# Residual additions moved from VectorE to GpSimd, between its powers, in three flows of a mixture / scan kernel

## The chip, the cores and the metric

The kernel runs on 1 core of one Trainium2 chip. The metric is the device time of one execution in microseconds; runs are compared by their median.

## The reference

Input is x of 8 batches x 512 tokens x 128 channels. Four layers follow each other, each in the same frame, `x = x + layernorm(layer(layernorm(x)))`:

```python
x = x + _layernorm(_L0_attn_ref(_layernorm(x), ...))   # a memory network, recurrent over chunks of 64 tokens
x = x + _layernorm(_L0_ffn_ref(_layernorm(x), ...))    # a mixture: top 2 of 8 experts, and a shared expert
x = x + _layernorm(_L1_attn_ref(_layernorm(x), ...))   # a state-space scan, 16 states, over the tokens
x = x + _layernorm(_L1_ffn_ref(_layernorm(x), ...))    # a second mixture: layernorm, router, top 2 of 8 experts
```

`_layernorm(x)` is `(x - mean) / sqrt(var + 1e-5)` over the 128 channels. What matters here is the seam between two layers: the output of a layer ("branch") is normalized, added to the residual x, and the new x is normalized for the next layer.

## The kernel before

All 4096 tokens stay on the chip: `xres` is [128 partitions, 32 tiles, 128 channels], and one batch is four tiles, 128x512 float32. The stages are: preparation, the recurrence of the memory, its output, first mixture (shared expert, scatter of rows sorted by expert, expert tiles, gather), scan, second mixture. Semaphores order the engines; each engine's program runs in the order in which it is written.

**A flow** is the seam behind a layer. There are three that the change touches: "memory" (behind the memory network, before routing), "mixture" (behind the first mixture's gather, before the scan's projections) and "scan" (behind the scan, before the second routing). The fourth seam, at the end of the kernel, has its own code. A flow goes over steps s = 0, 1, ...; a batch is in several phases at once:

- VectorE (`flow_vector`), step s: `finish(s)` completes the branch of batch s (memory: `bn_stats` of it, and at s = 0 and 4 the gating of a group of four batches; mixture: the weighted sum of two gathered rows and `bn_stats`; scan: nothing), `moments(s)` of the branch (`bn_aggr`, mean and variance, L165 to L171, which signals `var_ready`). Then for batch s-1: it waits for `normed`, adds the normalized branch to `xres` (L845), `bn_stats` of the new `xres` (L157), `moments` again ("fresh"; with `twice` it also makes `var2`, the variance of a layernorm of a layernorm, L173). Then `follow(s-2)`: pieces of the next layer. `vdo` makes VectorE wait for its own instruction.
- GpSimd (`flow_gpsimd`), step s: `rsqrts` of the branch of batch s, then `rsqrts` of the fresh moments of batch s-1. `rsqrts` waits for `var_ready`, raises the variance to the power -0.5 (L186), multiplies the shift (L190), with `twice` both again, and signals `rstd_ready`. VectorE gives `var_ready` in that same order.
- ScalarE (`flow_scalar`), step s: waits for `rstd_ready` of branch s-1 and normalizes its four tiles in place (`layer_norm`, L870, signals `normed`), then `follow`: normalizes `xres` of batch s-2 for the next layer (L870, or L1496 before the scan).

GpSimd's steps are called from two places. `scatter_gpsimd` runs all steps of the memory and scan flow ahead of its indirect DMAs (L1078); in the second mixture the last step, s = 8, comes after the two scatters of tile 0. `gather_gpsimd` runs the mixture's flow between the gathers (L1091): the steps 0 to 6 after the tiles 1, 4, 7, 10, 12, 14 and 16 of the second half (`AHEAD`), the steps 7 and 8 after them.

TensorE transposes the rows of a batch for the router (L968) and multiplies them by it (L976). The second mixture's follow has VectorE multiply and add layernorm gains on each batch's rows (L1718, L1719), and, in step 7, place the first half of the tokens (ranks and row numbers) for the scatter.

Two more semaphores are touched: `xxp_zero`, raised by VectorE's memset (L1408) at the start of the scan's preparation and awaited by ScalarE, and `pick_ready`, raised by the next instruction of VectorE (L1409, a cast) and awaited by TensorE at the start of the scan.

Of the kernel before, what the change touches and what calls it, by code (L numbers as in the profile page):

```python
# [15 lines left out]
ALU = mybir.AluOpType  # L16
# [4 lines left out]
BATCH, SEQ, H = 8, 512, 128  # L21
TOKENS = BATCH * SEQ
TILES = TOKENS // P
TPB = SEQ // P
# [61 lines left out]
def build(nc, x_d, packed_d, up0_d, down0_d, up1_d, down1_d, out_d):  # L86
    ctx = ExitStack()
    with ctx:
# [3 lines left out]
        def sem(name):  # L92
            return ctx.enter_context(nc.semaphore(name))


        xres = sb("xres", [P, TILES, H])
# [45 lines left out]
        def sg(name):  # L142
            if name not in S:
                S[name] = sem(name)
            return S[name]
# [4 lines left out]
        def vdo(v, i):  # L150

            i.then_inc(v_step, cv.one())
            v.wait_ge(v_step, cv.now)
# [637 lines left out]
        o_all = tiles(big[2])  # L791
# [40 lines left out]
        def flow_vector(v, name, src, finish, twice, follow, lag, eps=None):  # L832


            branch, fresh = {}, {}
            for s in range(BATCH + 2 + lag):
                if s < BATCH:
                    finish(s)
                    branch[s] = moments(v, s * TPB, (s + 1) * TPB, eps=eps)
                if 0 <= s - 1 < BATCH:  # L840
                    b = s - 1
                    four = slice(b * TPB, (b + 1) * TPB)
                    n_normed[0] += 1
                    v.wait_ge(sg("normed"), n_normed[0])
                    vdo(v, nc.vector.tensor_tensor(xres[:, four, :], xres[:, four, :], src[:, four, :], ALU.add))  # L845
                    stats(v, xres, b)
                    fresh[b] = moments(v, b * TPB, (b + 1) * TPB, twice)
                if s >= 2:
                    follow(s - 2)
            asked_of[name] = (branch, fresh)  # L850

        n_normed = [0]
# [18 lines left out]
                                         scale=by[:, t:t + 1])  # L871
            return i

        def flow_gpsimd(s, twice):

            for lag, both in ((0, False), (1, twice)):
                if 0 <= s - lag < BATCH:
                    rsqrts((s - lag) * TPB, (s - lag + 1) * TPB, both)

        zeros = sb("zeros", [P, H])  # L880
# [26 lines left out]
        rows = tiles(big[0])  # L907
# [434 lines left out]
        got = [tiles(big[0]), tiles(big[1])]  # L1342
# [16 lines left out]
            experts_tensor(pe, 0)  # L1359

        def moe0_gpsimd(pool):
            scatter_gpsimd(pool, 0, [rows, rows], lambda s: flow_gpsimd(s, False))

            gather_gpsimd(pool, 0, got, lambda s: flow_gpsimd(s, True))


        dt, xc, sz = big[0], big[1], big[2]
        f_res = tiles(big[3])
# [4 lines left out]
        xxp = carve("xxp", [P, 2, SEQ + 2])  # L1373
# [31 lines left out]

        def ssm_start(v):

            nc.vector.memset(xxp[:, :, 0:SEQ + 2], 0.0).then_inc(sg("xxp_zero"), 1)  # L1408
            nc.vector.tensor_copy(pick[0:ROWS], par("pick")[0:ROWS, :, None].broadcast_to([ROWS, 2 * STATE, P])  # L1409
                                  ).then_inc(sg("pick_ready"), 1)  # L1410
            v.sem_inc(sg("cv_free"), 2)

        def ssm_slot_vector(v, s):
# [69 lines left out]
        def ssm_slot_scalar(act, s, asked):  # L1483
            p = s % 2
            if s == 0:
                act.sem_inc(sg("z_ready"), 2)
                act.sem_inc(sg("xz_free"), 2)
                act.sem_inc(sg("xc_ready"), 2)
                act.sem_inc(sg("bc_read"), 1)
                act.wait_ge(sg("xxp_zero"), 1)  # L1490
            if in_batch(s, 0):
                act.wait_ge(sg("rstd_ready"), asked)
                act.wait_ge(sg("f_turned"), s + 1)
# [166 lines left out]
            batches_on(pool, batch)  # L1660
            gate(BATCH - 1)
        def scan_tensor(pe):
            pe.wait_ge(sg("pick_ready"), 1)
            pe.wait_ge(sg("bc_third"), BATCH)
            pe.wait_ge(sg("dt_ready"), 1)

# [44 lines left out]
        xe = [tiles(big[0]), tiles(big[1])]  # L1711
# [85 lines left out]
            experts_tensor(pe, 1)  # L1797

        def moe1_gpsimd(pool):
            scatter_gpsimd(pool, 1, xe, lambda s: flow_gpsimd(s, True))  # L1800
            gather_gpsimd(pool, 1, xe, lambda s: None)

        def moe1_sync(sync):
# [142 lines left out]
```

## Time and profile before

| | us |
|---|---|
| median of 3 runs | 1140.87 (1140.22 to 1144.42) |
| the profiled execution, its time | 1141.99 |
| its span in the trace | 1140.2 |
| PE busy | 772.5 (68%) |
| VectorE (DVE) busy | 724.9 (64%) |
| ScalarE (ACT) busy | 560.7 (49%) |
| GpSimd (POOL) busy | 585.8 (51%) |

The page of the profile gives busy times over the whole span; the stages have different limits. By the times of L845 in the trace, the memory flow lies at 212 to 252 us, the mixture flow at 470 to 580 us and the scan flow at 838 to 899 us. L12 is line 12 of the kernel. A timeline row has start, duration, engine, line, operation and tiles, and in brackets how long the engine had idled and what ended that. "POOLq" and "DVEq" are the engines' instruction queues.

### The profile page before, as it was taken

How to read it: one execution, taken by the hardware profiler on the slowest of the kernel's cores; microseconds unless marked ns; L12 is line 12 of the kernel's file. 1: busy time of each engine (PE TensorE's matmuls, PEld its weight loads, DVE VectorE, ACT ScalarE, POOL GpSimd, SP SyncE). 2: the span in 40 equal slices, each digit the busy share in tenths (PEclk: the TensorE clock that was granted, in tenths of full speed). 3: DMA queues.
4: the chain of work that ended last, by engine and by line, in shares of the span. 5: the costliest groups of instructions: out<-in, count | busy, mean ns of one | idle time of the engine just before them, and what ended most of it. 6: DMA issues, size and time to landing. Idle time of an engine off the chain costs nothing. (4 is left out here: it accounts for less than half of the span.)

```text
span 1140.2 us, 16348 instructions
## 1 busy us (share of the span) xinstructions
PE 772.5 (68%) x3624; PEld 435.5 (38%) x3625; DVE 724.9 (64%) x2047; ACT 560.7 (49%) x1297; POOL 585.8 (51%) x639
## 2 busy tenths in 40 slices
PE   3583888558869999336628888888835209999900
PEld 3321555354546666212203333333314206666600
DVE  5667888666413333568659999999969633333363
ACT  1251111562235555237667777777745315555563
POOL 2102442341774063477308788888856577217164
PEclk9885555659979999766859899989965558999955
DMA  9300000000133243411000000000000013324222
GB/s 343 97 1 0 2 0 1 0 1 10 54 97 109 74 123 107 147 28 28 1 1 0 1 0 0 0 0 0 0 1 0 26 56 121 96 83 125 77 78 79
DMA packets 69854, 56.02 MB, mean 49 GB/s; under 512 B 5680, under 2 KB 65072, under 8 KB 69168
## 3 DMA queue, kind: packets, MB, share of 16 engines
q1 hardware_dynamic: 61328, 35.18, 10.3%
q0 software_dynamic: 8192, 16.79, 5.2%
q10 hardware_dynamic: 288, 3.54, 0.7%
q8 instruction: 17, 0.28, 0.1%
q14 instruction: 29, 0.24, 0.1%
HBM read 29.27 MB, written 26.21 MB: 49 GB/s over the span
## 5 line engine op out<-in xcount | busy, mean ns | idle before, releaser
L1091 POOL DMA_INDIRECT big<-made_rows,row_of x128 | 125.5, 981 | 181.6 <-DMA made_rows<-scratch 140.8
L1654 POOL TENSOR_TENSOR scratch<-scratch 128x512 f32<-128x512 f32 x128 | 160.7, 1270 | 77.6 <-DVE scratch L1568 38.6
L1274 DVE TENSOR_TENSOR scratch<-scratch,bank 128x256 f32<-128x256 f32 x160 | 67.3, 421 | 207.6 <-ACT scratch L1256 206.6
L1220 PE MATMUL bank<-experts_up,scratch 128*128 x320 | 168.8, 610 | 0.0
L1078 POOL DMA_INDIRECT sorted_rows<-big,row_of x128 | 123.7, 966 | 80.4 <-issue 37.8
L1568 DVE TENSOR_TENSOR_SCAN scratch<-bank,scratch 128x512 f32<-128x512 f32 x128 | 152.9, 1210 | 0.0
L1672 PE MATMUL bank<-scratch,pk 128*128 128x512 f32 x256 | 141.4, 636 | 1.3 <-POOL scratch L1654 0.5
L186 POOL TENSOR_TENSOR rstd<-var,pow_c 128x4 f32<-128x4 f32 x72 | 78.2, 1085 | 81.0 <-DVE var L169 45.4
L1617 ACT ACTIVATE bank<-big,scratch 128x512 f32 (+1 forms) x128 | 88.4, 691 | 55.3 <-DVE scratch L1568 54.8
L1256 ACT ACTIVATE scratch<-bank 128x256 f32<-128x256 f32 x160 | 61.3, 383 | 97.7 <-PE bank L1220 97.7
L1238 PE MATMUL bank<-experts_down,scratch 128*128 x640 | 98.8, 277 | 0.2
L1238 PEld LDWEIGHTS bank<-experts_down,scratch 128*128 128x128 f32 x640 | 84.0, 191 | 1.7 <-issue 0.5
L1691 PE MATMUL bank<-scratch 96*128 (+1 forms) x128 | 53.6, 418 | 40.6 <-ACT scratch L1620 39.5
L1230 PEld LDWEIGHTS bank<-pk,scratch 128*128 128x128 f32 x320 | 43.8, 141 | 96.3 <-issue 63.0
L1595 DVE TENSOR_TENSOR scratch<-big,bank 128x512 f32<-128x512 f32 x104 | 69.3, 667 | 13.5 <-PE bank L1688 12.9
L1620 ACT ACTIVATE scratch<-bank 128x512 f32<-128x512 f32 x128 | 74.1, 579 | 6.9 <-PE bank L1691 5.8
L1215 PE MATMUL bank<-pk,scratch 128*128 128x128 f32 x160 | 45.4, 283 | 41.2 <-DMA scratch<-sorted_rows 39.0
L1251 ACT ACTIVATE scratch<-bank 128x128 f32<-128x128 f32 x160 | 44.3, 277 | 53.9 <-PE bank L1215 39.2
L870 ACT ACTIVATE big<-big,shift,rstd 128x128 f32<-128x128 f32 x128 | 52.2, 481 | 35.8 <-POOLq L196 35.3
L1230 PE MATMUL bank<-pk,scratch 128*128 128x128 f32 x320 | 62.5, 277 | 6.3 <-issue 5.8
L1261 ACT ACTIVATE scratch<-bank 128x256 f32<-128x256 f32 x160 | 60.7, 379 | 8.1 <-PE bank L1230 8.0
L968 PE MATMUL bank<-pk,big 128*128 128x128 f32 x64 | 17.8, 434 | 66.2 <-DVE big L1719 41.8
(263 smaller groups left out, 1507.9 us busy)
## 6 DMA issues: line engine op xcount, KB each, us to landing
scratch<-sorted_rows SPq DMA_DIRECT2D x40, 256.0 KB, 2.9
made_rows<-scratch SPq DMA_DIRECT2D x40, 256.0 KB
sorted_rows<-zeros SPq DMA_DIRECT2D x2, 2560.0 KB, 25.0
experts_up<-up ACTq DMA_DIRECT2D x1, 2304.0 KB, 10.1
xres<-x SPq DMA_DIRECT2D x4, 512.0 KB, 9.1
sorted_rows<-big,row_of POOLq DMA_INDIRECT x128, 2.2
big<-made_rows,row_of POOLq DMA_INDIRECT x128, 2.6
experts_up<-up SPq DMA_DIRECT2D x1, 2048.0 KB, 8.6
```

What stands on the lines that cost most here:

```text
L186: nc.gpsimd.tensor_tensor(rstd[:, lo:hi], var[:, lo:hi], pow_c[:, lo:hi], ALU.pow).then_inc(p_step, cp.one())
L1078: nc.gpsimd.indirect_dma_start(rows_d[n][h][:, :], bass.IndirectOffsetOnAxis(ap=row_of[:, k, t:t + 1], axis=0), src[k][:, t, :], None).the ...
L1091: nc.gpsimd.indirect_dma_start(dst[k][:, t, :], None, made_d[n][h][:, :], bass.IndirectOffsetOnAxis(ap=row_of[:, k, t:t + 1], axis=0)).the ...
L1220: nc.tensor.matmul(bank[:, GU + o, :], xT2[:, o, :], experts_up[:, e, :], start=True, stop=True).then_inc(sg("gu_done"), 1)
L1230: i = nc.tensor.transpose(bank[:, HT + o, c * P:(c + 1) * P], hb[:, o, c * P:(c + 1) * P], ident)
L1238: i = nc.tensor.matmul(bank[:, YB + o, 0:H], hTb[:, o, c * P:(c + 1) * P], experts_down[:, e, c, :], start=(c == 0), stop=(c == 1))
L1568: nc.vector.tensor_tensor_scan(sta[:, s % 4], da[:, s % 2], db[:, s % 4], 0.0, ALU.mult, ALU.add).then_inc(sg("state_ready"), 1)
L1595: nc.vector.tensor_tensor(db[:, s % 4], at_b(dt, b), bank[:, BB + s % 2, :], ALU.mult).then_inc(sg("db_ready"), 1)
L1617: nc.scalar.activation(da[:, s % 2], at_b(dt, b), ACT.Exp, scale=neg_a[:, 1, s:s + 1]).then_inc(sg("da_ready"), 1)
L1620: nc.scalar.activation(cs[:, s % 4], bank[:, CB, :], ACT.Identity).then_inc(sg("cs_ready"), 1)
L1654: nc.gpsimd.tensor_tensor(yc8[:, s % 8], sta[:, s % 4], cs[:, s % 4], ALU.mult).then_inc(sg("yc_ready"), 1)
L1672: nc.tensor.matmul(bank[:, Y_B, :], ident, yc8[:, s % 8], start=(s == 0), stop=(s == STATE - 1)).then_inc(sg("y_summed"), 1)
```

## The change

In the three flows, the addition of the normalized branch to `xres` is made by GpSimd in `flow_gpsimd`, in the second half of its step: after the branch powers of batch s and ahead of the fresh powers of batch s-1. GpSimd waits there for `normed` (ScalarE) and signals the new semaphore `x_added`; VectorE waits for `x_added` in place of `normed`, and goes on with `bn_stats`. `flow_gpsimd` is now told the branch's tensor: `o_all` in the memory and mixture flow, `f_res` in the scan flow. The addition of the last seam (L1768) stays on VectorE. `xxp_zero` and `pick_ready` become one semaphore, `ssm_set`, with the counts 1 and 2.

```diff
                     n_normed[0] += 1
-                    v.wait_ge(sg("normed"), n_normed[0])
-                    vdo(v, nc.vector.tensor_tensor(xres[:, four, :], xres[:, four, :], src[:, four, :], ALU.add))
+                    v.wait_ge(sg("x_added"), n_normed[0])
                     stats(v, xres, b)
                     fresh[b] = moments(v, b * TPB, (b + 1) * TPB, twice)
...
-        def flow_gpsimd(s, twice):
+        n_added = [0]
+
+        def flow_gpsimd(s, twice, src):
 
             for lag, both in ((0, False), (1, twice)):
                 if 0 <= s - lag < BATCH:
+                    four = slice((s - lag) * TPB, (s - lag + 1) * TPB)
+                    if lag == 1:
+                        n_added[0] += 1
+                        nc.gpsimd.wait_ge(sg("normed"), n_added[0])
+                        nc.gpsimd.tensor_tensor(xres[:, four, :], xres[:, four, :], src[:, four, :],
+                                                ALU.add).then_inc(sg("x_added"), 1)
                     rsqrts((s - lag) * TPB, (s - lag + 1) * TPB, both)
...
-            scatter_gpsimd(pool, 0, [rows, rows], lambda s: flow_gpsimd(s, False))
-
-            gather_gpsimd(pool, 0, got, lambda s: flow_gpsimd(s, True))
+            scatter_gpsimd(pool, 0, [rows, rows], lambda s: flow_gpsimd(s, False, o_all))
+
+            gather_gpsimd(pool, 0, got, lambda s: flow_gpsimd(s, True, o_all))
...
-            nc.vector.memset(xxp[:, :, 0:SEQ + 2], 0.0).then_inc(sg("xxp_zero"), 1)
+            nc.vector.memset(xxp[:, :, 0:SEQ + 2], 0.0).then_inc(sg("ssm_set"), 1)
             nc.vector.tensor_copy(pick[0:ROWS], par("pick")[0:ROWS, :, None].broadcast_to([ROWS, 2 * STATE, P])
-                                  ).then_inc(sg("pick_ready"), 1)
+                                  ).then_inc(sg("ssm_set"), 1)
...
-                act.wait_ge(sg("xxp_zero"), 1)
+                act.wait_ge(sg("ssm_set"), 1)
...
-            pe.wait_ge(sg("pick_ready"), 1)
+            pe.wait_ge(sg("ssm_set"), 2)
...
-            scatter_gpsimd(pool, 1, xe, lambda s: flow_gpsimd(s, True))
+            scatter_gpsimd(pool, 1, xe, lambda s: flow_gpsimd(s, True, f_res))
```

## Rows read from the trace of the kernel before

**Rows 1.** page, section 4, the chain that ended last: its shares of the span by line

```profile
PE bank L1220 6%; PE bank L1238 3%; POOL big L1091 3%; POOL sorted_rows L1078 2%; PE bank L1230 2%; POOL rstd L186 1%; ACT big L870 1%; PE bank L1215 1%; PE bank L1672 1%; DVE scratch L1568 1%; ACT big L1778 0%; DVE st L157 0%; ACT scratch L1620 0%; POOL shift L190 0%; PE bank L1691 0%
```

**Rows 2.** view of one source line, L845: durations min/median/max; idle before it

```profile
L845 DVE TENSOR_TENSOR xres<-xres,big x24: 681/691/693, 216.2 to 893.2; 128x512 f32<-128x512 f32 x24
  ACT big L870: 25.0, 9
```

**Rows 3.** timeline, memory flow, one step: start us, duration us, engine, line [idle before]

```profile
239.75 0.68 DVE L845 TENSOR_TENSOR xres<-xres,big 128x512 f32<-128x512 f32 x1
...
239.91 1.39 POOL L186 TENSOR_TENSOR rstd<-var,pow_c 128x4 f32<-128x4 f32 x1 [0.27 <-DVE var L171]
...
240.46 0.87 DVE L157 BATCH_NORM_STATS2 st<-xres 128x6 f32<-128x128 f32 x4
...
241.86 0.16 DVE L169 TENSOR_SCALAR var<-mv 128x4 f32<-128x4 f32 x1
...
242.10 1.01 POOL L186 TENSOR_TENSOR rstd<-var,pow_c 128x4 f32<-128x4 f32 x1 [0.53 <-DVE var L169]
...
243.19 0.20 POOL L190 TENSOR_TENSOR shift<-neg_mean,rstd 128x4 f32<-128x4 f32 x1
...
243.65 1.39 POOL L186 TENSOR_TENSOR rstd<-var,pow_c 128x4 f32<-128x4 f32 x1 [0.27 <-DVE var L171]
```

**Rows 4.** waits of GpSimd, 475 to 544 us: waiter, releaser, us, times, longest

```profile
POOL big L1091 <- issue: 7.3, 24, 0.3
POOL big L1091 <- POOL shift L190: 4.1, 5, 0.8
POOL rstd L186 <- POOL shift L190: 1.1, 6, 0.2
```

**Rows 5.** timeline, mixture flow

```profile
487.68 3.34 POOL L1091 DMA_INDIRECT big<-made_rows,row_of  x1 [0.30 <-issue]
...
487.96 2.22 DVE L1409 CAST scratch<-pk 96x4096 bf16<-96x4096 f32 x1
...
533.32 0.68 DVE L845 TENSOR_TENSOR xres<-xres,big 128x512 f32<-128x512 f32 x1
...
538.71 1.47 POOL L186 TENSOR_TENSOR rstd<-var,pow_c 128x4 f32<-128x4 f32 x1
...
544.08 0.69 DVE L845 TENSOR_TENSOR xres<-xres,big 128x512 f32<-128x512 f32 x1
...
552.93 0.69 DVE L845 TENSOR_TENSOR xres<-xres,big 128x512 f32<-128x512 f32 x1 [2.69 <-ACT big L870]
```

**Rows 6.** timeline, scan flow

```profile
843.20 0.69 DVE L845 TENSOR_TENSOR xres<-xres,big 128x512 f32<-128x512 f32 x1 [2.57 <-ACT big L870]
...
861.66 0.87 DVE L157 BATCH_NORM_STATS2 st<-xres 128x6 f32<-128x128 f32 x4
...
861.86 1.01 POOL L186 TENSOR_TENSOR rstd<-var,pow_c 128x4 f32<-128x4 f32 x1 [0.18 <-POOL shift L190]
...
863.39 1.01 POOL L186 TENSOR_TENSOR rstd<-var,pow_c 128x4 f32<-128x4 f32 x1 [0.24 <-DVE var L173]
...
866.39 1.01 POOL L186 TENSOR_TENSOR rstd<-var,pow_c 128x4 f32<-128x4 f32 x1 [0.18 <-POOL shift L190]
...
870.00 0.69 DVE L845 TENSOR_TENSOR xres<-xres,big 128x512 f32<-128x512 f32 x1
```

**Rows 7.** groups by line and shape, GpSimd: busy us, mean ns, idle before

```profile
L1654 POOL TENSOR_TENSOR scratch<-scratch 128x512 f32<-128x512 f32 x128 | 160.7, 1270 | 77.6 <-DVE scratch L1568 38.6 <-ACT scratch L1624 38.3 <-PE bank L1672 0.4
```

**Rows 8.** timeline, memory flow: first addition, group gate, last rows for routing

```profile
216.20 0.69 DVE L845 TENSOR_TENSOR xres<-xres,big 128x512 f32<-128x512 f32 x1 [1.67 <-ACT big L870]
...
225.62 0.16 DVE L169 TENSOR_SCALAR var<-mv 128x4 f32<-128x4 f32 x1
...
232.18 0.15 DVE L171 TENSOR_TENSOR var<-mv,rms_eps 128x4 f32<-128x4 f32 x1
...
251.57 1.65 ACT L870 ACTIVATE big<-xres,shift,rstd 128x128 f32<-128x128 f32 x4 [1.81 <-POOLq L196]
```

## The prediction, made before the changed kernel was timed

> **What bounds the kernel now.** I read first the chain of work that ended last, by line [rows 1]: no line holds much of it, but the powers (L186, GpSimd) and the normalizations (L870, ScalarE) stand in it together with the expert matmuls, so the three flows are serial stretches between the long stages, and time lost in one is not made up elsewhere. Then the line that the change moves, L845 [rows 2]: 24 additions on VectorE, 0.69 us each; before 9 of them VectorE had idled for the normalized rows, before the other 15 it had not. Then the timeline of one steady step of each flow.
>
> Memory flow [rows 3]: one step takes 3.74 us (239.91 to 243.65, from branch power to branch power). VectorE runs back to back (add 0.68, statistics and moments of the new residual, statistics and moments of the next branch). GpSimd does a branch power and shift, waits 0.53 us, does the fresh power and shift, waits 0.27 us. VectorE is the bound, GpSimd has 0.80 us to spare.
>
> Mixture flow: GpSimd issues the gathers between its powers, and from 475 to 544 us it waits for nobody but itself: its gaps are "issue" or its own shifts [rows 4]. VectorE idles for ACT's rows, which wait for GpSimd's powers. GpSimd is the bound, with no room, and VectorE is close behind: its additions of the batches 5 and 6 start with no idle [rows 5].
>
> Scan flow [rows 6]: 4.53 us a step (861.86 to 866.39). VectorE is back to back, and GpSimd has only 0.24 us left before the fresh power and 0.18 before the next branch power.
>
> **The order that the change makes.** GpSimd runs in program order. Until now a step s of it was: branch power of batch s, fresh powers of batch s-1. VectorE made the addition of batch s-1 while the branch power ran (add at 239.75, power at 239.91 [rows 3]) and followed with statistics and moments, which the fresh power needs. Now it is: branch power of s, wait for the normalized rows of s-1, add, fresh powers of s-1. The fresh powers need what VectorE makes out of that very sum. So GpSimd itself has to stand still for VectorE's round (4 bn_stats, 4 bn_aggr, the small scalings) between the add and the fresh powers, and VectorE stands still while the branch power and the add run. What overlapped becomes one chain. Queued behind the new wait on GpSimd are the fresh powers, in the mixture flow also the next gathers; behind VectorE's wait for x_added is all of its step.
>
> **Cost of the pieces.** The add on GpSimd: no row shows it there, but the same shape, type and operation (128x512 f32, two SBUF inputs) takes 1.270 us x128 on L1654 [rows 7]. I take 1.27; bounds 0.69 (as fast as VectorE, [rows 2]) and 1.96 (it loses one VectorE operation's 0.69 to contention each time). Branch power with its shift: 242.10 to 243.39, 1.29 us. From its end to the add I take 0.18, the gap that GpSimd has between a shift and its next waiting power [rows 6]. From the add to VectorE's statistics 0.06, an estimate from 241.86 + 0.16 to 242.10 (0.08) in [rows 3]. The wait for the normalized rows costs nothing: the rows of s-1 hang on the branch power of s-1, a whole step earlier; only the first add waits for them, as now (216.20, 843.20 [rows 6, 8]).
>
> **Memory flow.** From the statistics (240.46) over fresh variance and branch variance of the next batch to its power (243.65) VectorE needs 3.19 us [rows 3]; the fresh power (1.29) fits beside it. New step: 1.29 + 0.18 + 1.27 + 0.06 + 3.19 = 5.99 us, against 3.74. Rolled from the first add at 216.23: branch power 2 at 216.23 + 1.27 + 0.06 + 3.19 = 220.75, power 3 at 226.74. In step 4 VectorE also gates the second group, so that from fresh variance to branch variance it takes 6.55 (225.78 to 232.33 [rows 8]) and not 1.55: fresh variance 2 at 226.74 + 1.47 + 1.27 + 0.06 + 1.56 = 231.10, power 4 at 231.10 + 6.55 + 0.08 = 237.73, power 7 three steps later at 255.70. Its step ends with the fresh power of 6 at 255.70 + 1.47 + 1.27 + 0.06 + 1.56 + 0.08 + 1.29 = 261.43; then add 7 and the last fresh power, 0.18 + 1.27 + 0.06 + 1.56 + 0.08 + 1.29 = 4.44, so ACT's rows 7 start at 265.95. Before, 251.57 [rows 8]. **+14.4 us**. Here I use a power of 1.01 throughout. While VectorE's add runs beside it, it takes 1.39 (239.91), else 1.01 (242.10) [rows 3]; the change takes that neighbour away. The Trainium skill's "SBUF — State Buffer", section "Who interferes with whom", has that a VectorE instruction with two SBUF inputs contends with a GpSimd instruction that reads SBUF; the trace agrees with 0.38 us. If the powers stayed at 1.39, the sum would be 8 x 0.38 = 3 us more.
>
> **Scan flow.** Here the fresh moments have one more scaling: from statistics (861.66) to the fresh power (863.39) 1.73; from there over both fresh powers to the next branch power (866.39) 3.00 [rows 6]. New step: 1.29 + 0.18 + 1.27 + 0.06 + 1.73 + 3.00 = 7.53, against 4.53. First add at 843.23; the first step lacks the neighbours L1718 and L1719 (about 7.2), then five of 7.53: add 6 starts at 888.1, ends at 889.4; before it ended at 870.69 [rows 6]. +18.7; everything behind it (VectorE's placing of the first share, then the scatter) hangs on VectorE's step there. The last add, between the scatters, costs the difference 1.27 - 0.69 = 0.6. **+19.3 us**.
>
> **Mixture flow.** Between the branch shift and the fresh power GpSimd had a gap of 0.18; now it has 0.18 + 1.27 + 0.06 + 1.73, +3.06. GpSimd is saturated, so nothing covers it: five steps (1 to 5) put step 6 from 538.71 to 554.0 [rows 5]. There power 1.47, shift 0.20, gap 0.18, add 1.27: add 5 ends at 557.2, where VectorE's ended at 534.0, +23.2. From here VectorE's own round decides (534.01 to 544.17, 10.15 [rows 5]): branch variance 7 at 567.3; then 0.08 + 1.29 + 0.18 + 1.27, add 6 ends at 570.1 against 544.77, +25.4; the last add 0.6 more than VectorE's at 552.93. Two terms go down: VectorE's idle inside that round (some 0.6) goes, and the gather that took 3.34 instead of 0.94 beside VectorE's cast (487.68, 487.96 [rows 5]) may fall into a wait, 0 to 2.4. **+25.5 us**.
>
> **Semaphores.** xxp_zero and pick_ready become counts 1 and 2 of ssm_set. Both are signalled by VectorE in order, the reader of the second is the scan, behind the whole mixture flow: nothing.
>
> **Sum.** 14.4 + 25.5 + 19.3 = 59.2 us on the profiled execution's 1141.99: 1201.2. The median of the runs is 1.1 lower than that execution: 1200.
>
> **Rivals.**
> A, faster: VectorE is relieved. 15 adds of 24 start with VectorE back to back [rows 2]; with their gap each is 0.73 us, 11 us, giving 1130. The Trainium skill's "Perfetto Trace Analysis", section "Optimizing Scalar/DVE Operations", says that with DVE saturated, offloading some work to GPSIMD may make sense. This decides if the sum of batch s-1 is ready before VectorE has ended the moments of s, so if GpSimd has 1.27 us free ahead of the branch power. It has 0.80, 0 and 0.42 us a step, and the add stands behind that power. 0.03; something near zero, with gains and losses in balance, 0.02.
> B, GpSimd only pays its own instruction, with VectorE's round beside other work of GpSimd: 24 x (1.27 + 0.18) = 34.8, less the memory flow's spare 8 x 0.80 = 6.4: +28, 1169. Against it: the fresh powers come right behind the add and need its sum. In the mixture one could think of gathers filling the gap, but they are behind them too. 0.04.
> C, one flow is off the path that ends last (the memory flow, whose successor is the shared expert): 59 - 14 = +45, 1186. Against it: VectorE, PE and ACT all come out of the flow together. 0.08.
> D, contention: each add on GpSimd takes 1.96: 24 x 0.69 = 16.6 more, 1217. Against it: VectorE mostly waits while the add runs, and L1654 keeps to 1.27 beside VectorE's scans. 0.08.
> Forecast, 1190 to 1210: 0.75. That the change does not do what it says can't be: the engine is written in the instruction.
>
> **How the numbers follow.** The likeliest case gives 1200. 8 in 10 takes in C and D: 1178 to 1217. A change of 0.5% (5.7 us) is about what a measurement of this kernel can tell from none: faster 0.03, same 0.02, slower 0.95.
>
> **What would show it.** Twenty-four 128x512 adds on GpSimd of about 1.27 us; steps of about 6.0 us (memory) and 7.5 us (scan), in the mixture flow 3 us more each than before; GpSimd idle 1.6 to 1.8 us before each fresh power, put down to VectorE's variance; VectorE idle some 2.8 us before each bn_stats of xres, put down to GpSimd's add; powers of the memory flow at 1.01. I would be wrong if VectorE found x_added already raised, if GpSimd's add were far from 1.27, or if a stage after a flow started no later.

## The result, and the profile after

| | before, us | after, us |
|---|---|---|
| median of the runs (3 before the prediction, 4 here) | 1140.84 | 1203.27 (1199.09 to 1204.12) |
| the profiled execution | 1141.99 | 1203.02 |
| its span | 1140.2 | 1201.2 |

The changed kernel is slower: ratio 1.0533, 95% interval 1.05 to 1.0566. The 1200 that was predicted is 3.3 us short.

The page of the changed kernel: a line of section 1, busy times (us, share of the span, instructions), and one of section 4, the chain that ended last, by line. The new code moves the lines behind it by 7: L1091 is now L1098, L1220 is L1227, L1654 is L1661; L870 is L869 now. The addition is L883.

```profile
PE 775.6 (65%) x3624; PEld 436.6 (36%) x3625; DVE 708.8 (59%) x2023; ACT 559.7 (47%) x1297; POOL 615.8 (51%) x663
...
PE bank L1227 6%; PE bank L1245 3%; POOL big L1098 2%; POOL sorted_rows L1085 2%; DVE scratch L1575 2%; POOL rstd L186 2%; PE bank L1237 2%; PE bank L1679 1%; PE bank L1222 1%; POOL xres L883 1%; ACT scratch L1627 1%; DVE st L157 1%; DVE scratch L1602 1%; PE bank L1698 1%; ACT big L869 1%
```

Busy times hardly tell of 61 us. VectorE is busy 16.1 us less (24 additions of 0.69), GpSimd 30.0 us more (24 of 1.26), and no engine's share says where the other half of the loss is. The chain says a little more than in [rows 1]: GpSimd's addition and the powers have risen in it. The rest has to be read stage by stage.

The view of one source line, the new one (durations in ns, min/median/max):

```profile
L883 POOL TENSOR_TENSOR xres<-xres,big x24: 1259/1264/1277, 215.8 to 954.5; 128x512 f32<-128x512 f32 x24
its engine sat idle before it (us, times) until:
  ACT big L869: 5.6, 5
  POOL shift L190: 3.4, 19
who waited for it (us, times):
  DVE st L157: 105.9, 24
```

One row of GpSimd's waits over the whole span (waiter, releaser, us, times, longest):

```profile
POOL rstd L186 <- DVE var L173: 27.9, 16, 1.7
```

Here is the change in three numbers. Each addition takes 1.26 us and not 0.69 [rows 2]. GpSimd now waits 1.7 us for VectorE before each of 16 fresh powers of the two later flows, where in their steady steps it had 0.18 in the mixture flow and 0.24 in the scan flow [rows 4, 6]. And VectorE, which in 15 of 24 cases had not waited at all [rows 2], waits in all 24, for 105.9 us in sum.

The memory flow, one step (timeline: start, duration, engine, line, tiles, idle before). It answers to [rows 3]:

```profile
248.90 1.01 POOL L186 TENSOR_TENSOR rstd<-var,pow_c 128x4 f32<-128x4 f32 x1 [0.26 <-DVE var L171]
...
250.36 1.28 POOL L883 TENSOR_TENSOR xres<-xres,big 128x512 f32<-128x512 f32 x1 [0.18 <-POOL shift L190]
...
251.67 0.87 DVE L157 BATCH_NORM_STATS2 st<-xres 128x6 f32<-128x128 f32 x4 [2.85 <-POOL xres L883]
...
253.31 1.02 POOL L186 TENSOR_TENSOR rstd<-var,pow_c 128x4 f32<-128x4 f32 x1 [1.67 <-DVE var L169]
...
254.86 1.01 POOL L186 TENSOR_TENSOR rstd<-var,pow_c 128x4 f32<-128x4 f32 x1 [0.26 <-DVE var L171]
...
265.62 1.65 ACT L869 ACTIVATE big<-xres,shift,rstd 128x128 f32<-128x128 f32 x4 [2.44 <-POOLq L196]
```

From branch power to branch power it is 5.96 us (248.90 to 254.86), before 3.74. GpSimd and VectorE take turns: VectorE idles 2.85 us while branch power and addition run, GpSimd idles 1.67 us while VectorE makes statistics and moments.

The mixture flow, to be held against [rows 5]:

```profile
517.84 4.00 POOL L186 TENSOR_TENSOR rstd<-var,pow_c 128x4 f32<-128x4 f32 x1 [1.74 <-DVE var L173]
517.91 0.92 DVE L1415 MEMSET scratch<- 128x1028 f32 x1 [0.15 <-issue]
518.75 2.22 DVE L1416 CAST scratch<-pk 96x4096 bf16<-96x4096 f32 x1
...
544.98 1.05 POOL L186 TENSOR_TENSOR rstd<-var,pow_c 128x4 f32<-128x4 f32 x1
...
546.48 1.27 POOL L883 TENSOR_TENSOR xres<-xres,big 128x512 f32<-128x512 f32 x1 [0.18 <-POOL shift L190]
...
549.49 1.02 POOL L186 TENSOR_TENSOR rstd<-var,pow_c 128x4 f32<-128x4 f32 x1 [1.74 <-DVE var L173]
...
558.54 1.05 POOL L186 TENSOR_TENSOR rstd<-var,pow_c 128x4 f32<-128x4 f32 x1
...
595.20 1.26 POOL L883 TENSOR_TENSOR xres<-xres,big 128x512 f32<-128x512 f32 x1 [3.27 <-ACT big L869]
```

The scan flow, one step and the last addition, to be held against [rows 6]:

```profile
914.43 1.01 POOL L186 TENSOR_TENSOR rstd<-var,pow_c 128x4 f32<-128x4 f32 x1 [0.18 <-POOL shift L190]
...
915.89 1.26 POOL L883 TENSOR_TENSOR xres<-xres,big 128x512 f32<-128x512 f32 x1 [0.18 <-POOL shift L190]
...
917.18 0.87 DVE L157 BATCH_NORM_STATS2 st<-xres 128x6 f32<-128x128 f32 x4 [3.93 <-POOL xres L883]
...
918.72 0.68 DVE L1725 TENSOR_TENSOR big<-big,pk 128x512 f32<-128x512 f32 x1
...
918.89 1.39 POOL L186 TENSOR_TENSOR rstd<-var,pow_c 128x4 f32<-128x4 f32 x1 [1.74 <-DVE var L173]
...
921.97 1.01 POOL L186 TENSOR_TENSOR rstd<-var,pow_c 128x4 f32<-128x4 f32 x1 [0.18 <-POOL shift L190]
...
930.98 1.26 POOL L883 TENSOR_TENSOR xres<-xres,big 128x512 f32<-128x512 f32 x1 [0.18 <-POOL shift L190]
```

A step is 7.54 us (914.43 to 921.97), before 4.53.

To place the whole loss, the span of each profiled execution is cut at the first branch statistics of the memory flow (first row of L157 on `big`), the first matmul of the shared expert (before L1115, after L1122), the first and the last of the scans of states (before L1568, after L1575), and the end:

| us | to the memory flow | memory flow | shared expert, experts, mixture flow | scan stage | scan flow, second mixture | span |
|---|---|---|---|---|---|---|
| before | 211.5 | 46.5 | 337.1 | 235.4 | 309.7 | 1140.2 |
| after | 211.0 | 61.0 | 366.0 | 234.4 | 328.8 | 1201.2 |
| difference | -0.5 | +14.5 | +28.9 | -1.0 | +19.1 | +61.0 |

All of the loss is in the three stretches with a flow. The 28.9 has two parts: from the shared expert's first matmul to the first gather of the second half (469.24 before, 486.12 after, each from 258.0 and 272.1) it is 2.8 us, and from that gather to the first scan 26.0. The 2.8 lies ahead of the mixture flow, on engines that the change doesn't touch.

### The profile page after: what moved, and what is told of

Its sections match the earlier page's. It is cut to its first block and busy times, and to the rows that moved or that the text cites. A ratio compares the mean times of both kernels' runs of the same rounds, so it can differ in the third digit from the quotient of the medians.

```text
span 1201.2 us, 16348 instructions
## 1 busy us (share of the span) xinstructions
PE 775.6 (65%) x3624; PEld 436.6 (36%) x3625; DVE 708.8 (59%) x2023; ACT 559.7 (47%) x1297; POOL 615.8 (51%) x663
## 5 line engine op out<-in xcount | busy, mean ns | idle before, releaser
L1098 POOL DMA_INDIRECT big<-made_rows,row_of x128 | 122.7, 958 | 180.9 <-DMA made_rows<-scratch 140.0
L1661 POOL TENSOR_TENSOR scratch<-scratch 128x512 f32<-128x512 f32 x128 | 160.7, 1270 | 76.2 <-DVE scratch L1575 38.1
L1227 PE MATMUL bank<-experts_up,scratch 128*128 x320 | 168.6, 609 | 0.0
L1575 DVE TENSOR_TENSOR_SCAN scratch<-bank,scratch 128x512 f32<-128x512 f32 x128 | 152.9, 1210 | 0.0
L1263 ACT ACTIVATE scratch<-bank 128x256 f32<-128x256 f32 x160 | 61.3, 383 | 97.5 <-PE bank L1227 97.5
L157 DVE BATCH_NORM_STATS2 st<-xres 128x6 f32<-128x128 f32 x128 | 27.8, 280 | 107.7 <-POOL xres L883 105.9
L869 ACT ACTIVATE big<-big,shift,rstd 128x128 f32<-128x128 f32 x128 | 52.2, 482 | 33.8 <-POOLq L196 33.3
```

The costliest lines, as they stand in the source:

```text
L1098: nc.gpsimd.indirect_dma_start(dst[k][:, t, :], None, made_d[n][h][:, :], bass.IndirectOffsetOnAxis(ap=row_of[:, k, t:t + 1], axis=0)).the ...
L1227: nc.tensor.matmul(bank[:, GU + o, :], xT2[:, o, :], experts_up[:, e, :], start=True, stop=True).then_inc(sg("gu_done"), 1)
L1575: nc.vector.tensor_tensor_scan(sta[:, s % 4], da[:, s % 2], db[:, s % 4], 0.0, ALU.mult, ALU.add).then_inc(sg("state_ready"), 1)
L1661: nc.gpsimd.tensor_tensor(yc8[:, s % 8], sta[:, s % 4], cs[:, s % 4], ALU.mult).then_inc(sg("yc_ready"), 1)
```

## The experiments

The theory: GpSimd's place for the addition, behind the branch power and ahead of the fresh powers that need the new sum, turns two overlapping engines into one chain; the longer addition adds its 0.58 us to the chain, 24 times. Rivals: GpSimd pays for the additions as an engine with no room, wherever they stand; contention of the two engines' operands; one flow is off the path.

### Where the addition stands

Experiment e1_add_first keeps the addition on GpSimd, but ahead of both powers of the step.

```diff
+            if 0 <= s - 1 < BATCH:
+                four = slice((s - 1) * TPB, s * TPB)
+                n_added[0] += 1
+                nc.gpsimd.wait_ge(sg("normed"), n_added[0])
+                nc.gpsimd.tensor_tensor(xres[:, four, :], xres[:, four, :], src[:, four, :],
+                                        ALU.add).then_inc(sg("x_added"), 1)
             for lag, both in ((0, False), (1, twice)):
...
                 if 0 <= s - lag < BATCH:
-                    four = slice((s - lag) * TPB, (s - lag + 1) * TPB)
-                    if lag == 1:
-                        n_added[0] += 1
-                        nc.gpsimd.wait_ge(sg("normed"), n_added[0])
-                        nc.gpsimd.tensor_tensor(xres[:, four, :], xres[:, four, :], src[:, four, :],
-                                                ALU.add).then_inc(sg("x_added"), 1)
```

Expected:

> The changed kernel, but GpSimd makes the addition of batch s-1 ahead of the branch powers of batch s, no longer between them and the fresh powers. Same instructions, same engines, same waits. Chain theory (time is lost because VectorE's statistics lie alone between GpSimd's add and its fresh power, behind branch power and add): the round of 1.7 us now lies beside the branch power (1.29 + 0.18), so a step gets about 1.45 us shorter: memory 4.5 us (changed kernel 5.96), scan 6.1 (7.54), mixture 1.5 less per step; 7 + 6 + 6 steps x 1.45 = 28 us, 1175 us in all. Instruction theory (only GpSimd's own 24 x 1.26 us and what they block count, wherever they stand): no change, 1203. The reason for a faster kernel (VectorE relieved) would give below 1141.

Measured: 1170.45 us, ratio 1.0253 (1.023 to 1.0275) against the kernel before on the same chip. Its timeline, memory flow:

```profile
235.40 1.26 POOL L881 TENSOR_TENSOR xres<-xres,big 128x512 f32<-128x512 f32 x1 [0.34 <-ACT big L869]
...
236.62 1.02 POOL L186 TENSOR_TENSOR rstd<-var,pow_c 128x4 f32<-128x4 f32 x1
...
236.69 0.87 DVE L157 BATCH_NORM_STATS2 st<-xres 128x6 f32<-128x128 f32 x4 [1.45 <-POOL xres L881]
...
238.09 0.16 DVE L169 TENSOR_SCALAR var<-mv 128x4 f32<-128x4 f32 x1
...
238.33 1.01 POOL L186 TENSOR_TENSOR rstd<-var,pow_c 128x4 f32<-128x4 f32 x1 [0.42 <-DVE var L169]
...
239.42 0.20 POOL L190 TENSOR_TENSOR shift<-neg_mean,rstd 128x4 f32<-128x4 f32 x1
...
239.80 1.26 POOL L881 TENSOR_TENSOR xres<-xres,big 128x512 f32<-128x512 f32 x1 [0.18 <-ACT big L869]
```

The same 24 instructions of 1.26 us stand there, yet the step is 4.40 us and not 5.96, because the branch power (236.62) now runs beside VectorE's statistics (236.69). GpSimd idles 0.42 us before the fresh power and not 1.67. That is 32.8 us of span given back (1201.2 to 1168.4), over half of the loss, for the place alone; 31.9 of it lie in the three stretches with a flow, which cost +4.1, +16.9 and +9.6 here. The expected 1175 was some 4.5 us above the measured time: a memory step became 1.56 us shorter and not 1.45, and ahead of the memory flow, where nothing differs, this execution was 1.7 us shorter than that of the changed kernel. The rival of the mere instruction, 1203 here, is out. What stays, 0.66 us a step in the memory flow (4.40 less 3.74), is a smaller round of the same kind: the addition 1.26, its handover 0.03, VectorE's statistics and moments until the fresh variance at 238.25 1.56, the handover 0.08, the fresh power and shift 1.29, and 0.18 to the next addition. Together that is the 4.40, and within it both engines still have idle time. ScalarE's rows for the next addition were ready at 239.65, only 0.03 us behind the shift, so they are nearly as late.

### The order alone

Experiment e2_order_only takes the other half away: VectorE makes the addition again, but only when GpSimd has come to the place and says so.

```diff
                     v.wait_ge(sg("x_added"), n_normed[0])
+                    vdo(v, nc.vector.tensor_tensor(xres[:, four, :], xres[:, four, :], src[:, four, :], ALU.add))
...
                         nc.gpsimd.wait_ge(sg("normed"), n_added[0])
-                        nc.gpsimd.tensor_tensor(xres[:, four, :], xres[:, four, :], src[:, four, :],
-                                                ALU.add).then_inc(sg("x_added"), 1)
+                        nc.gpsimd.sem_inc(sg("x_added"), 1)
```

Expected:

> The changed kernel, but GpSimd, at the place of its addition, only waits for the normalized rows and signals; VectorE makes the addition itself after that signal. GpSimd has no addition at all: only the order of the changed kernel is left. Chain theory: each step keeps the chain branch power, add, statistics, fresh power, with VectorE's 0.69 + 0.04 in place of GpSimd's 1.26 + 0.04: 24 x 0.55 = 13 us less than the changed kernel, 1190. Instruction theory: the kernel before, 1141. Contention between the two engines: part of the difference, up to 24 x 0.38 = 9 us, would come back as powers of 1.39 us.

Measured: 1181.78 us, ratio 1.0358 (1.0341 to 1.0375). Its timeline, memory flow:

```profile
246.02 0.69 DVE L845 TENSOR_TENSOR xres<-xres,big 128x512 f32<-128x512 f32 x1 [1.54 <-POOLq L884]
...
248.39 1.01 POOL L186 TENSOR_TENSOR rstd<-var,pow_c 128x4 f32<-128x4 f32 x1 [2.54 <-DVE var L169]
...
251.40 0.69 DVE L845 TENSOR_TENSOR xres<-xres,big 128x512 f32<-128x512 f32 x1 [1.54 <-POOLq L884]
```

GpSimd does no addition and no extra work, and still two thirds of the loss is there (39.5 of 62.4 us): the step is 5.38 us, of which 1.64 over the old 3.74 is order, and 5.96 less 5.38 = 0.58 is the longer addition. VectorE's 1.54 us of idle and GpSimd's 2.54 are the two halves of the taking of turns. The time came out some 8 us below the expected 1190. By stages the three stretches with a flow cost +9.9, +21.4 and +13.8. About 6 of the 8 lie outside the flows: the scan stage is 3.5 us shorter than before where the changed kernel's was 1.0 shorter, of the 2.8 us ahead of the mixture flow's first gather 0.5 are left, and the part ahead of the memory flow is 1.4 us shorter than in the changed kernel.

### GpSimd's time alone, without the wait

Experiment e3_idle_add leaves the kernel before as it is, and adds to GpSimd, in front of the fresh powers, an addition of a spare buffer to itself, 128x512. It is extra work, on zeros written at the start, that no other instruction reads or waits for.

```diff
+        spare = sb("spare", [P, TPB, H])
...
             for lag, both in ((0, False), (1, twice)):
                 if 0 <= s - lag < BATCH:
+                    if lag == 1:
+                        nc.gpsimd.tensor_tensor(spare[:, :, :], spare[:, :, :], spare[:, :, :], ALU.add)
                     rsqrts((s - lag) * TPB, (s - lag + 1) * TPB, both)
```

Expected:

> The kernel before, with one more 128x512 f32 addition on GpSimd (a spare buffer to itself, nobody waits for it) at the place where the changed kernel has its own; VectorE still adds and waits for nobody new. Only the price of GpSimd's instruction is left, without the round to VectorE. Chain theory: memory step 1.29 + 0.18 + 1.27 + 0.18 + 1.29 + 0.18 = 4.4 us against 3.74 (7 x 0.65 = 5 us), mixture 6 x 1.3 = 8, scan step 5.9 against 4.53 (6 x 1.4 = 8): +21 us, 1162. Instruction theory: all of the loss, 1200. If VectorE were the only bound: 1141.

Measured: 1162.67 us, ratio 1.0175 (1.0153 to 1.0197). Its timeline, memory flow:

```profile
240.84 1.39 POOL L186 TENSOR_TENSOR rstd<-var,pow_c 128x4 f32<-128x4 f32 x1 [0.26 <-DVE var L171]
...
242.68 1.04 POOL L882 TENSOR_TENSOR spare<-spare 128x512 f32<-128x512 f32 x1 [0.18 <-POOL shift L190]
242.72 1.03 DVE L167 TENSOR_SCALAR neg_mean<-mv 128x4 f32<-128x4 f32 x1
...
243.90 1.02 POOL L186 TENSOR_TENSOR rstd<-var,pow_c 128x4 f32<-128x4 f32 x1 [0.18 <-DVE var L169]
...
245.45 1.39 POOL L186 TENSOR_TENSOR rstd<-var,pow_c 128x4 f32<-128x4 f32 x1 [0.26 <-DVE var L171]
```

The same kernel, two source lines (ns min/median/max, first and last start):

```profile
L882 POOL TENSOR_TENSOR spare<-spare x24: 1037/1038/1259, 217.4 to 914.4; 128x512 f32<-128x512 f32 x24
...
L167 DVE TENSOR_SCALAR neg_mean<-mv x64: 169/170/1034, 5.8 to 1154.5; 128x4 f32<-128x4 f32 x64
```

So rival B's mechanism, GpSimd pays its own instruction, is worth about a third of the loss when it is set up by itself (20.4 of 62.4 us; the spare addition took 1.04 us and not 1.26, so this is on the low side, by an estimated 24 x 0.22 = 5 us at most). But the step of the memory flow shows that even this is not simply GpSimd's time. It grew from 3.74 to 4.61 us, by 0.87, and VectorE's tiny scaling L167 took 1.03 us beside GpSimd's addition where its usual time is 0.17: 0.86 more, on the engine that bounds this flow. Without that hold GpSimd's own rows would still fill about 4.5 us (two powers with shifts, 1.04, and its gaps), so here the two explanations give nearly the same time, and the run can't part them. The Trainium skill's "SBUF — State Buffer", section "Who interferes with whom", has that `tensor_scalar` can enter modes that contend for the port pair which VectorE shares with GpSimd, and that who issues first holds the pair while the other waits; this trace agrees, with GpSimd first by 0.04 us (242.68, 242.72).

In the changed kernel the additions have no such neighbour, as the wait keeps VectorE idle while they run (1.26 us, at most 1.28). That speaks against rival D.

### One flow at a time

Experiments e4_memory_only, e5_mixture_only and e6_scan_only make the change in one flow each and leave the addition to VectorE in the two others. The edit of e4 (the others name "mixture" and "scan"):

```diff
+                    if name == "memory":
+                        n_moved[0] += 1
+                        v.wait_ge(sg("x_added"), n_moved[0])
+                    else:
+                        v.wait_ge(sg("normed"), n_normed[0])
+                        vdo(v, nc.vector.tensor_tensor(xres[:, four, :], xres[:, four, :], src[:, four, :], ALU.add))
...
                     if lag == 1:
                         n_added[0] += 1
-                        nc.gpsimd.wait_ge(sg("normed"), n_added[0])
-                        nc.gpsimd.tensor_tensor(xres[:, four, :], xres[:, four, :], src[:, four, :],
-                                                ALU.add).then_inc(sg("x_added"), 1)
+                        if name == "memory":
+                            nc.gpsimd.wait_ge(sg("normed"), n_added[0])
+                            nc.gpsimd.tensor_tensor(xres[:, four, :], xres[:, four, :], src[:, four, :],
+                                                    ALU.add).then_inc(sg("x_added"), 1)
```

Expected:

> The addition is moved to GpSimd in the memory flow alone; in the mixture and scan flow VectorE makes it as before. Chain theory: +14.4 us for the flow, and the trace of the changed kernel shows 2.8 us more between this flow and the mixture's first gather, where TensorE's first groups of matmuls (L1115 before) took 6.46 and 5.40 us in place of 5.16 and 3.70: +17, 1158. If those 2.8 us come from elsewhere: +14, 1155. If a flow's loss were hidden where the others don't lose: less than 1150.

> The addition is moved to GpSimd in the mixture flow alone. Chain theory: +3.06 us in each of the steps 1 to 5, then VectorE's place behind GpSimd's add and the last two steps, +25.5 forecast, +26 read in the trace of the changed kernel: 1166. A theory by instruction (8 of 24 additions, each costing the same share of the 62 us): +21, 1162.

> The addition is moved to GpSimd in the scan flow alone. Chain theory: +19.3 forecast, +19.9 read in the trace of the changed kernel: 1160. The three kernels with one flow moved should add up to the whole change (62 us) if the flows are independent stretches of the path that ends last; clearly less or more would mean that they hide or feed each other.

Measured, with the stages cut as above (difference to before):

| | median us | ratio (95%) | memory flow | shared expert to mixture flow | scan stage | scan flow to end |
|---|---|---|---|---|---|---|
| e4_memory_only | 1158.31 | 1.015 (1.0128 to 1.0172) | +14.5 | +1.1 | -0.2 | -0.5 |
| e5_mixture_only | 1166.92 | 1.0221 (1.0202 to 1.0241) | 0.0 | +28.3 | -4.3 | +1.5 |
| e6_scan_only | 1159.06 | 1.015 (1.0126 to 1.0174) | 0.0 | +0.1 | -2.5 | +19.1 |

Each flow costs in its own stretch what it costs in the full change (14.5, 28.9, 19.1), none is hidden, and none gives back what another loses. Rival C is out. The medians add up to 16.7 + 25.3 + 17.4 = 59.4 us, against 62.4 for the whole change, and the spans of the profiled executions to 58.5 against 61.0. In the scan stage the three together are 6.0 us below the change (-7.0 and -1.0); small differences in the other stretches, 3.5 us in all, go the other way.

They also bear on whose the 2.8 us of the shared expert are. If they came from the changed memory flow, e4 would have them and e5 not. It is the other way round: from the shared expert's first matmul to the first gather of the second half, e4 takes 0.5 us more than before, and e5, with its memory flow untouched, 2.4. The window view shows it (us; busy time of PE, PEld, DVE, ACT and POOL with instructions; granted clock of TensorE, DMA share, GB/s), and the timeline the matmul groups of that stretch. The window of the kernel before:

```profile
262.00:270.00 8.00, 5.63 (x20) 2.72 (x19) 4.91 (x14) 1.73 (x2) 0.00 (x0) 1.00 0.00 0
```

Its timeline:

```profile
258.03 5.16 PE L1115 MATMUL bank<-big,experts_up 128*128 128x512 f32 x8 [0.43 <-DVEq L1160]
265.56 3.70 PE L1115 MATMUL bank<-big,experts_up 128*128 128x512 f32 x8 [2.37 <-DVE scratch L1166]
```

The changed kernel, the same stretch 14 us later:

```profile
276.00:284.00 8.00, 5.63 (x8) 2.03 (x7) 4.03 (x11) 1.02 (x1) 0.00 (x0) 0.71 0.00 0
```

Its timeline:

```profile
272.08 6.46 PE L1122 MATMUL bank<-big,experts_up 128*128 128x512 f32 x8 [0.43 <-DVEq L1167]
280.91 5.40 PE L1122 MATMUL bank<-big,experts_up 128*128 128x512 f32 x8 [2.37 <-DVE scratch L1173]
```

And the window of e5_mixture_only:

```profile
262.00:270.00 8.00, 5.63 (x9) 2.25 (x8) 4.15 (x12) 1.02 (x1) 0.00 (x0) 0.71 0.00 0
```

The first two groups of the shared expert take 5.16 + 3.70 us where the clock granted from 262 to 270 us is 1.00 (the 2.4 GHz level), and 6.46 + 5.40 where the same stretch, 14 us later, has 0.71, between the two levels (1.2 and 2.4 GHz). That is 3.0 us. In e5_mixture_only, at 0.71 too, the two groups take 6.08 and 5.29 us; in e4_memory_only 5.62 and 3.70. In all these kernels TensorE came out of the flow's short transposes at 0.50, the 1.2 GHz level.

### Half of the addition

Experiment e7_half_add gives VectorE the first two of the four tiles, as soon as the rows are normalized, and GpSimd the other two in the place that the change gives it. If it is the length of GpSimd's addition that the chain carries, the loss of e2's order stays and half of the rest goes.

```diff
+                    v.wait_ge(sg("normed"), n_normed[0])
+                    two = slice(b * TPB, b * TPB + TPB // 2)
+                    vdo(v, nc.vector.tensor_tensor(xres[:, two, :], xres[:, two, :], src[:, two, :], ALU.add))
                     v.wait_ge(sg("x_added"), n_normed[0])
...
-                        nc.gpsimd.tensor_tensor(xres[:, four, :], xres[:, four, :], src[:, four, :],
+                        two = slice((s - lag) * TPB + TPB // 2, (s - lag + 1) * TPB)
+                        nc.gpsimd.tensor_tensor(xres[:, two, :], xres[:, two, :], src[:, two, :],
```

Expected:

> The changed kernel, but VectorE adds the first two tiles of a batch as soon as they are normalized and GpSimd only the other two, at its place between the powers. Chain theory: a 128x256 f32 addition with two SBUF inputs took 0.655 us on GpSimd in the trace of before (16 of them in the recurrence), so the chain is 0.61 us shorter per step, VectorE's half (0.42) lies in its own idle time: 24 x 0.61 = 15 us less than the changed kernel, 1188. If the hand-over between the engines and not the instruction were what costs: about 1203. In the order-only kernel the chain without GpSimd's addition gave 1182, so the result should lie between that and 1203.

Measured: 1192.54 us, ratio 1.0458 (1.0436 to 1.048). Its timeline, memory flow:

```profile
242.91 1.12 POOL L186 TENSOR_TENSOR rstd<-var,pow_c 128x4 f32<-128x4 f32 x1 [0.26 <-DVE var L171]
...
244.49 0.73 POOL L887 TENSOR_TENSOR xres<-xres,big 128x256 f32<-128x256 f32 x1 [0.18 <-POOL shift L190]
...
248.50 1.12 POOL L186 TENSOR_TENSOR rstd<-var,pow_c 128x4 f32<-128x4 f32 x1 [0.26 <-DVE var L171]
```

The loss is 52.5 us (1192.54 less 1140.01), 11.1 less than that of the whole addition on the same chip (1203.64, below), so the length of GpSimd's addition does count; it is 4.5 us over the expected 1188. A step is 5.59 us, 0.37 less than 5.96: GpSimd's half addition takes 0.73, not the 0.655 of the expectation, and the branch power has its neighbour on VectorE back, 1.12 us in place of 1.01. Both together are 0.2 us a step, an estimated 4.5 us in 24 steps. (The 0.655 is that of L496, which is no addition: it multiplies by a second input that is repeated over the elements.) By stages the three stretches with a flow give back 8.2 us of the changed kernel's 62.5, and the scan stage 1.6; that the estimate meets the 4.5 is in part chance.

### The changed kernel a second time

Experiment e8_changed_again is the changed kernel itself, with no edit, to see whether the clock of the shared expert and of the scan stage comes back.

Expected:

> The changed kernel itself, on the same chip as the half addition. 1203 within 2 us. It also asks whether the lengths that went with TensorE's granted clock are a property of the change: the first 8 us behind TensorE's start in the shared expert at a clock of 0.71 and not 1.00 (about 2.5 us), the scan stage at 0.94 or 0.97 (235 or 232 us between its first and last state). If they belong to the change, they come again (shared stage 51 us, scan stage 234.4); if they are the clock's own, they may come out otherwise.

Measured: 1203.64 us, ratio 1.0557 (1.0535 to 1.0579). The stages from the memory flow on repeat within 0.2 us (61.1, 365.9, 234.4, 328.6), the part ahead of it within 0.7 (211.7), and the granted clock does too:

```profile
276.00:284.00 8.00, 5.63 (x8) 2.07 (x7) 3.45 (x10) 1.02 (x1) 0.00 (x0) 0.71 0.00 0
```

So the lower clock at the shared expert came in both profiled executions of this program. The changed memory flow is not needed for it (e5) and did not bring it alone (e4); what does is open. The other kernels were profiled once each, so it isn't shown that theirs would come again.

No experiment beat the kernel before.

## Why the prediction was right, point by point

**The order** as the prediction told it is what happens, and e1 and e2 show it from both sides: the place without GpSimd's addition costs 39.5 us (1181.78 less 1142.24, the kernel before on that chip), the addition in a better place 28.2 (1170.45 less 1142.24). The whole is 62.4.

**Cost of the pieces.** Addition 1.27: measured 1.26. The line it was taken from, L1654, multiplies and does not add, so it is not the same operation, as the prediction has it; the time held all the same. Branch power with shift 1.29, gap 0.18: measured 1.09 + 0.38 up to the addition (248.90 to 250.36), the same 1.46. Handover 0.06: 0.03 (250.36 + 1.28 to 251.67). The powers of the memory flow are at 1.01, as the prediction chose, and do not stay at 1.39; the 3 us that hung on this did not come. The wait for the normalized rows is no new one in the steady steps. That only the first addition waits for them did not hold: GpSimd waits in 5 of 24 cases, 5.6 us in all, also before the last addition of each flow. The longest, 3.27 us, is before the last one of the mixture flow, where VectorE had waited 2.69 [rows 5].

**Memory flow, +14.4.** Steps 5.96 for 5.99. The sum as written comes to 265.87; the 265.95 holds 0.08 more, for which no term is given. ACT's last rows start at 265.62 instead of 265.95; the flow began 0.5 us earlier than before, so it costs 14.5 us (265.62 less 251.57, plus 0.5).

**Scan flow, +19.3.** Steps 7.54 for 7.53, with two small errors against each other: the fresh power has got a neighbour on VectorE (918.72) and takes 1.39 us for 1.01, and from it to the next branch power it is 3.08 us for 3.00; the pieces ahead of it came out 0.07 shorter. From the start of the first addition to the end of the seventh it takes 27.49 us before (843.20 to 870.69) and 46.17 after (886.07 to 932.24): +18.7, as forecast. From the first scatter to the third, with the last addition between them, it takes 9.60 (889.82 to 899.42) and 10.21 (951.05 to 961.26): +0.6, as forecast. The stretch as a whole has 19.1, since what lies around the flow is 0.9 longer ahead of the first power, 0.3 shorter in the placing and 0.8 shorter behind the scatters.

**Mixture flow, +25.5.** The sum came out at 26.0, with one term mis-sized and one that went the other way. "Five steps" of +3.06 are measured at +3.27 without the cast. One of them, from branch power to branch power, takes 13.56 us (544.98 to 558.54) against 10.27 before (518.19 to 528.46), +3.29. The piece put in is right: from the end of the branch shift to the fresh power 3.19 us (546.30 to 549.49) for 0.18, +3.01. The branch power is 0.41 shorter (1.05 for 1.46, its neighbour on VectorE is gone), the stretch from the fresh power to the first gather 0.46 longer (the second shift takes 0.69 us, at 552.00, beside VectorE's L1435 and L1440), the four gathers 0.24 longer. The prediction had left the neighbours out, and they took more than they gave. The term that went the other way is "may fall into a wait, 0 to 2.4" down: the gather no longer met VectorE's cast, but a fresh power met the cast and the memset ahead of it (517.84; 517.91 and 518.75), and took 4.00 us for 1.02; 3.0 us were lost where 2.4 had been. Together step 6 stands 16.5 us later than before, counted from the first gather (572.09 less 538.71, less 16.9), for the 15.3 of the forecast. From there VectorE's round decides, as told: the branch variance of batch 7 ends at 584.17, which less 16.9 is 567.3, the forecast to a tenth. That tenth is luck. The addition of batch 5 ended at 574.88, which less 16.9 is 558.0 and not 557.2; the round from there to the variance took 9.3 us and not 10.15, mostly because its idle times of 0.25 and 0.41 went. The forecast had put these (0.6) down as a saving still to come; they were spent against the later addition, and the 26.0 stayed. The last addition ends at 596.46 for 553.62, 26.0 us of it within the flow.

**Semaphores, nothing.** The kernels of e4, e5 and e6 have `ssm_set` too. In e6 the stretch up to the scan, with the mixture flow as before, is 0.1 us longer than before, so the merged semaphore costs nothing that shows.

**Left out of the sum.** The 2.8 us at the shared expert and the -1.0 of the scan stage belong to no step of the prediction, and the change touches no instruction there. With them it is 59.2 + 1.8 = 61.0, the measured difference of the spans; the flows' errors of +0.1, +0.5 and -0.2 and the -0.5 ahead of them cancel to 0.1. The nearness of the total is thus better than that of its parts. So the forecast of the profiled execution, 1201.2, was 1.8 us low; the other 1.5 us of the 3.3 lie between profiled executions and medians.

**Rivals.** A, relief of VectorE: its waits for the sum grew to 105.9 us. B: its own mechanism cost 20.4 us in e3, and the change 62.4. That its +28 is nearly the 28.2 of e1 is chance as far as is shown, since e1's step is a round through both engines and not GpSimd's own time. C: e4, e5 and e6 exclude it. D: additions at 1.26 with a maximum of 1.28 exclude it. The signs that were named (24 additions, steps of 6.0 and 7.5, GpSimd's idle of 1.67 to 1.75 before the fresh powers, VectorE's 2.85 in the memory flow) are there; VectorE's idle in the scan flow was 3.93, more than the 2.8 that was named for all.

## What to carry to other kernels

An operation may go to an idler engine only if that engine reaches it before the giver needs the result, and has something else to do until the giver's next answer: ask what stands ahead of it and behind it in the new engine's order, not how busy the engines are. Here two engines that shared a step by overlap (3.74 us) became one chain (5.96 us), and the instruction's own extra length was the smaller part of it (0.58 of 2.22). If the operation has to move, put it ahead of work that doesn't need it: that alone brought 32.8 of the 61.0 us back, though it still left this kernel slower than with the addition on VectorE.

## What was not expected of the hardware

**GpSimd holds up even a tiny one-input instruction of VectorE.** Beside GpSimd's 128x512 addition a 128x4 scaling took 1.03 us instead of 0.17 (e3_idle_add), as long as the addition itself. The other way round, GpSimd's power took 4.00 us beside VectorE's memset of 0.92 and cast of 2.22 us, and 1.39 beside a two-input addition (918.89). It had begun 0.07 us ahead of the memset and 0.91 ahead of the cast, and ended 0.87 behind the cast: by the recorded starts the first one was the one held up here, which differs from the rule cited under e3_idle_add, and the measurement stands.

**An addition of a buffer to itself was shorter**: 1.04 us (L882, median 1038 ns), against 1.26 with two different tiles of the same size. The buffer held zeros, and whether the shared operand or the data make the difference is open. Half the size is more than half of the time, 0.73 us for 128x256.

**TensorE's granted clock differs between profiled executions in a stage that is the same in all of the kernels.** The scan stage, with granted clock and PE's busy time, from the view of that stage in the kernel before:

```profile
595.10:830.50 235.40, 199.65 (x559) 77.28 (x558) 220.89 (x272) 173.18 (x307) 194.98 (x157) 0.93 0.00 0
```

In e5_mixture_only:

```profile
623.70:854.80 231.10, 194.25 (x559) 75.09 (x557) 220.75 (x273) 172.91 (x308) 194.91 (x157) 0.95 0.00 0
```

The busy times of VectorE, ScalarE and GpSimd agree within 0.5 us; PE's falls from 199.65 to 194.25 as the clock goes from 0.93 to 0.95, and the stage with it from 235.4 to 231.1 us. The ten profiled executions (of nine kernels) follow that order: 234.4 to 235.4 us at 0.93, 232.8 and 232.9 at 0.94, 231.1 and 231.9 at 0.95. A time of this stage is thus good to some 4 us here, and those of the unchanged flow stretches to 1 or 2 (e4, e5, e6), however exact the steps are. Whether the clock goes with the kernel or with the execution isn't shown: the changed kernel alone was profiled twice, with 0.93 both times.
